# A four-layer graph network on eight cores: first-layer inputs also given turned, contiguous loads, low parts on GpSimd, and a new written order

## The chip, the cores and the metric

The kernel runs on the 8 cores of one Trainium2 chip. Each core works on its own 16 of the 128 graphs and no core waits for another. The metric is the device time of the slowest core in microseconds (us); a lower number is better. Engines are called PE (TensorE matmul), PEld (TensorE weight load), ACT (ScalarE), DVE (VectorE), POOL (GpSimd) and SP (SyncE, which issues the transfers here).

## What is computed

128 graphs of 128 nodes with 256 features (float32) and one shared 128 x 128 adjacency matrix go through four layers, each followed by a residual and a layer norm:

```
x = layernorm(x + L0(x))   # 8-head attention masked by adj, projection w_proj, inner layer norm added: o + ln(o)
x = layernorm(x + L1(x))   # 8-head attention with biases bq, bk, bv, bo, masked by adj
x = layernorm(x + L2(x))   # norm_adj @ (x @ weight) + bias
x = layernorm(x + L3(x))   # A = adj @ x, C = A + b;  max over features of relu(A_j + (C - A)_i)
```

The products are taken at close to float32 accuracy: each operand is split into a high part (a cast to the fp32r type) and a low part (operand minus high part), and three products hi*hi, hi*lo and lo*hi are added up in PSUM.

## The kernel before

A core has 8 pairs of graphs (`NB = 2`). A unit of work is one attention layer of one pair: `("A", p)` is the first layer of pair p, `("B", p)` the second; `attention_units` (L52) puts A0, A1, A2 first, then B0, A3, B1, A4, ... and at the end B5, B6, B7. Layers 3 and 4 of a pair follow two to six steps after its B unit. Nothing is scheduled by a program: each engine has a list of calls, written out by hand for the first three units, as a function `step(u)` for units 3 to 13 (L552 for PE, L850 for ACT, L1188 for DVE, L1392 for POOL), and written out again for the last units. An engine runs its list in order and waits at a semaphore where a call needs one, with everything behind it on that engine waiting too.

One unit goes like this. `transpose_input` (L337) has PE transpose the pair's 128 x 256 inputs in four products of 128 x 128 into one PSUM bank. ACT casts that bank to `xT_hi` (`input_hi`, L699), DVE subtracts to get `xT_lo` (`input_lo`, L1002), which frees the bank. PE makes q, k and v (`project` L351, `project_v` L372) with 12 products each and ACT saves them (`save_q`, `save_k`, `save_v`). PE puts the mask into four score banks (`score_mask` L388; ACT writes one of the four itself, `seed_scores`) and adds the scores of 16 heads (`score` L400). DVE takes row maxima (`row_max` L1009), ACT the 16 exponentials with their sums (`exps` L728), DVE inverts the sums (`invert` L1015), POOL scales the probabilities in four operations of 128 x 512 (`scale_probs` L1348), PE transposes them (`probs_transpose` L416), ACT saves them (`save_probs` L747), and PE multiplies by v (`values`) and by the output weights (`output`). DVE and POOL add the residual and do the norms. PSUM has four banks for scores and a ring of four that every other product takes in turn (`take_bank` L312): a bank is free again when its reader has finished.

All loads are issued by SP from one list (L656 to L672), in this order: x of pair 0, the q weights, `adj`, the k and v weights, the output weights of layer 1, x of pair 1, four short column loads for the biases, the rows `b_proj` and `b_last` (one DRAM row read for all 128 partitions), x of pair 2, the four weights of layer 2 with the row `gamma` among them, the third layer's weights, and two more rows. `x` and the weights move as runs of 1 KB, since a partition takes 256 values from each of two places in DRAM. ACT splits each weight block as it lands (`split_weights` L693), DVE makes its low part (L995). At the start ACT's list (L793) is: xT_hi of unit 0, split q, split k, save q, split v, split out, save k. DVE makes the masks from `adj` (`make_masks` L969). PE runs five products on zeros before the first transpose and three behind it (`keep_warm`).

## Time and profile before

| | us |
|---|---|
| median of 3 runs (242.01 to 243.25) | 243.17 |
| the profiled execution | 245.66 |
| span of its slowest core (core 1) | 243.9 |
| spans of its eight cores | 238.4 to 243.9 |
| busy on core 1: PE / ACT / DVE / POOL | 216.8 / 201.3 / 197.5 / 149.6 |

The span runs from a core's first to its last instruction; 1.76 us of the profiled execution lie around it. In 40 equal slices of the span PE is at nine tenths or more from the seventh slice (after 37 us) to the 34th, ACT from the eighth to the 34th, and the DMA engines are at six to eight tenths in the first four slices, to 24 us, and nearly idle after that. Busy times of PE are modelled from a pipeline and are not PE at its peak. Idle time of an engine is put down to what released it.

### The profile page before, as it was taken

What the parts mean: (1) busy time and instruction counts of PE and PEld (TensorE: products, weight loads), DVE (VectorE), ACT (ScalarE), POOL (GpSimd) and SP (SyncE); (2) the same over time, 40 slices, a digit from 0 to 9 for tenths busy, and PEclk for the clock granted to TensorE, in tenths of its full rate; (3) what the DMA queues carried; (4) which work ended last, traced back from release to release, by engine and by line L of the source; (5) the groups of instructions that cost most, each with busy time, mean ns of one, the idle gap of its engine ahead of it and who ended that gap; (6) DMA issues with size and microseconds to landing.
All of it is one profiled execution on the core that took longest, in us unless ns stands there. A gap on an engine that the chain in (4) does not pass through costs nothing.

```text
span 243.9 us, 6593 instructions; the slowest of 8 cores (238.4 to 243.9 us)
## 1 busy us (share of the span) xinstructions
PE 216.8 (89%) x2354; PEld 187.0 (77%) x2354; DVE 197.5 (81%) x510; ACT 201.3 (83%) x743; POOL 149.6 (61%) x159
## 2 busy tenths in 40 slices
PE   7669999999999999999999999999999999893730
PEld 2559697989798989898989798889888889772510
DVE  1435479998948896989899989998999969899985
ACT  3249999999899989998999899989999999662520
POOL 1032447474747465767597648764877396978673
PEclk9988999999999999999999999999999999999555
DMA  6878000110010001000001000010001000010012
GB/s 136 161 131 227 28 3 1 46 46 1 3 43 3 0 19 33 0 3 0 3 3 45 0 3 3 11 35 4 1 3 43 3 1 3 1 46 0 22 63 89
DMA packets 7726, 7.70 MB, mean 32 GB/s; under 512 B 519, under 2 KB 7694, under 8 KB 7694
## 3 DMA queue, kind: packets, MB, share of 16 engines
q1 hardware_dynamic: 7694, 7.28, 11.7%
q8 instruction: 19, 0.31, 0.5%
q14 instruction: 13, 0.11, 0.2%
HBM read 5.18 MB, written 2.10 MB: 30 GB/s over the span
## 4 chain that ended last, share of the span: by engine, by line
PE 30%; DVE 21%; ACT 19%; POOL 13%; issue 10%; DMA 4%; SPq 1%; POOLq 0%; DVEq 0%
ACT probs L735 11%; PE ring L368 7%; POOL probs L1352 5%; PE ring L421 5%; PE ring L446 5%; DMA stage_A<-in_L_gnn_w_proj 4%; PE scores L411 4%; PE ring L384 3%; ACT pT L749 3%; POOL rstd_I L1372 2%; PE ring L484 2%; PE ring L434 2%; DVE stats_I L1044 2%; DVE pre_sum L1085 2%; DVE neg_max L1012 1%
## 5 line engine op out<-in xcount | busy, mean ns | idle before, releaser
L1352 POOL TENSOR_TENSOR probs<-probs,inv_denom 128x512 f32<-128x512 f32 x64 | 65.7, 1047 | 58.6 <-DVE inv_denom L1018 58.6
L735 ACT ACTIVATE probs<-scores,neg_max 128x128 f32<-128x128 f32 x256 | 93.0, 421 | 0.5 <-DVE neg_max L1012 0.5
L735 ACT ACTIVATION_READ_ACCUMULATOR probs<-scores,neg_max 128x1 f32 x256 | 66.5, 260 | 0.0
L1012 DVE TENSOR_REDUCE neg_max<-scores 128x4 f32<-128x512 f32 x64 | 40.9, 682 | 5.4 <-PE scores L411 5.4
L749 ACT COPY pT<-ring 128x512 f32<-128x512 f32 x64 | 37.2, 627 | 8.2 <-PE ring L421 7.9
L421 PE MATMUL ring<-ident,probs 128*128 128x128 f32 x256 | 36.1, 276 | 3.2 <-POOL probs L1352 2.6
L421 PEld LDWEIGHTS ring<-ident,probs 128*128 128x128 f32 x256 | 28.3, 140 | 8.9 <-issue 4.5
L411 PE MATMUL scores<-kT,qT 32*128 32x128 f32 x512 | 20.6, 288 | 2.7 <-ACT kT L717 2.0
L411 PEld LDWEIGHTS scores<-kT,qT 32*128 32x128 f32 x512 | 17.1, 187 | 7.0 <-issue 6.2
L434 PE MATMUL ring<-pT,v 128*32 128x128 f32 x512 | 18.7, 277 | 0.6 <-ACT pT L749 0.6
L1018 DVE RECIPROCAL inv_denom<-denom 128x8 f32<-128x8 f32 x32 | 6.3, 198 | 14.6 <-ACT probs L735 14.4
L434 PEld LDWEIGHTS ring<-pT,v 128*32 128x32 f32 x512 | 12.4, 109 | 5.0 <-issue 2.3
L1005 DVE TENSOR_TENSOR xT_lo<-ring,xT_hi 128x512 fp32r<-128x512 f32 x16 | 10.9, 681 | 6.4 <-ACT xT_hi L701 6.4
L368 PE MATMUL ring<-xT_hi,w_hi_A 128*128 128x256 f32 x64 | 13.4, 290 | 2.0 <-ACT w_hi_A L697 2.0
L701 ACT CAST xT_hi<-ring 128x512 fp32r<-128x512 f32 x16 | 10.3, 643 | 4.8 <-PE ring L348 4.8
L1322 POOL TENSOR_TENSOR resid_C<-x_in_C,b_conv 128x512 f32<-128x512 f32 (+1 forms) x9 | 10.5, 1170 | 5.8 <-DVE x_in_C L1061 5.7
L368 PE MATMUL ring<-xT_hi,w_hi_B 128*128 128x256 f32 x64 | 13.2, 287 | 0.0
L368 PE MATMUL ring<-xT_lo,w_hi_B 128*128 128x256 f32 x64 | 12.9, 283 | 0.2 <-DVE xT_lo L1005 0.2
L484 PE MATMUL ring<-norm_adj_T,x_in_C 128*128 128x128 f32 x64 | 10.0, 299 | 3.4 <-DVE x_in_C L1061 3.4
L484 PEld LDWEIGHTS ring<-norm_adj_T,x_in_C 128*128 128x128 f32 x64 | 8.2, 199 | 6.1 <-DVE x_in_C L1061 5.3
L368 PE MATMUL ring<-xT_hi,w_lo_A 128*128 128x256 f32 x64 | 12.8, 282 | 0.0
L368 PE MATMUL ring<-xT_lo,w_hi_A 128*128 128x256 f32 x64 | 12.6, 278 | 0.0
(139 smaller groups left out, 620.1 us busy)
## 6 DMA issues: line engine op xcount, KB each, us to landing
x_in_A<-in_x SPq DMA_DIRECT2D x8, 256.0 KB, 2.8
out<-result SPq DMA_DIRECT2D x7, 256.0 KB, 2.2
stage_A<-in_L_gnn_w_qkv SPq DMA_DIRECT2D x3, 256.0 KB, 7.0
stage_A<-in_L_gnn_w_proj SPq DMA_DIRECT2D x1, 256.0 KB, 10.2
stage_B<-in_L_gnn_Wq SPq DMA_DIRECT2D x1, 256.0 KB, 9.8
stage_B<-in_L_gnn_Wk SPq DMA_DIRECT2D x1, 256.0 KB, 12.1
stage_B<-in_L_gnn_Wv SPq DMA_DIRECT2D x1, 256.0 KB, 8.6
stage_B<-in_L_gnn_Wo SPq DMA_DIRECT2D x1, 256.0 KB, 10.9
```

The lines of the kernel that those rows point to most:

```text
L368: last = mm(to[:, oc * NB * P:(oc + 1) * NB * P], w[:, c, cols], x[:, c, :], start=(n == 0), stop=(n == len(terms) - 1))
L411: last = mm(scores[g][:, at:at + P], qT[u % 2][rows, c, b, :], kT[u % 2][rows, c, b, :], start=False, stop=end, skip_group_check=u > 0 and ...
L421: last = tr(to[:, g * P:(g + 1) * P], probs[u % 2][:, b, c * GROUPS + g, :], ident[:])
L434: last = mm(to[g * HD:(g + 1) * HD, at:at + P], v[u % 2][:, b, h * HD:(h + 1) * HD], pT[u % 2][:, b, c, g * P:(g + 1) * P], start=True, st ...
L446: last = mm(to[:, b * D:(b + 1) * D], x[:, c, b, :], w[:, c, :], start=(n == 0), stop=(n == len(terms) - 1))
L484: last = mm(to[:, at:at + P], x_in("C", p)[:, b, c * P:(c + 1) * P], norm_adj_T[:], start=True, stop=True)
L735: last = nc.scalar.activation(probs[s][:, b, h, :], scores[g][:, slot * P:(slot + 1) * P], ACT.Exp, bias=neg_max[s][:, g, slot:slot + 1], ...
L749: nc.scalar.copy(pT[u % 2][:, n // FC, n % FC, :], bank(f"pT{n}", u)[:]).then_inc(emptied_sem(f"pT{n}", u), 1)
L1005: tt(xT_lo[s][:].rearrange("p c t -> p (c t)"), bank("xT", u)[:], xT_hi[s][:].rearrange("p c t -> p (c t)").bitcast(F32), ALU.subtract).th ...
L1012: nc.vector.tensor_reduce(neg_max[u % 2][:, g, :], scores[g][:].rearrange("p (n k) -> p n k", k=P), AX_X, ALU.max, negate=True).then_inc(m ...
L1322: tt(resid(s, p)[:, of], x_in(s, p)[:, of], everywhere(bias)[:, of], ALU.add).then_inc(resid_ready[s], 1)
L1352: tt(probs_, probs_, by, ALU.mult).then_inc(probs_ready[b * FC + c], 1)
```

## The change

- `x` of a pair is given a second time, with features on the partitions (`x_turned`). For A units ACT makes `xT_hi` and POOL `xT_lo` from that copy. PE transposes only for B units, and an A unit takes no bank for its input.
- `input_lo` of A units is a POOL operation on two SBUF operands, ahead of the residual additions in the step before; DVE keeps it for B units.
- The host lays out x, the output, the weights and the bias rows so that a partition's part of a transfer is contiguous: 2 KB for x, `x_turned` and one weight block, 4 KB for two blocks of layer 2. The bias rows and columns come as two tensors repeated on the host, so that the four column loads, their transpose and the row loads go.
- SP's order: `x_turned` 0, the weights q, k, v, `x_turned` 1, `adj`, the output weights, first rows, x 0, two blocks of layer 2, `x_turned` 2, two blocks, later rows, x 1, the third layer's weights. x and `x_turned` have two buffers each, where x had three.
- Eight warm-up products stand in a row.
- The written order of PE, ACT, DVE and POOL is new throughout, within the same steps and with the same operations apart from those named.

```diff
-INPUTS = 3
+INPUTS = 2
 LEAD = 3
-WARM_UP = 5
-STILL_WARM = 3
+WARM_UP = 8
...
-        stage = {s: sb(f"stage_{s}", [P, FC, width]) for s, width in (("A", 4 * D), ("B", 4 * D), ("conv", D))}
+        stage = {s: sb(f"stage_{s}", [P, blocks, FC, D]) for s, blocks in (("A", 4), ("B", 4), ("conv", 1))}
...
-        column_rows = sb("column_rows", [7, P])
-        columns_7 = sb("columns_7", [P, 8])
-        b_proj = sb("b_proj", [P, D])
...
+        first_rows = sb("first_rows", [P, 2, D])
+        later_rows = sb("later_rows", [P, 3 * D + 8])
+        b_proj, b_last = first_rows[:, 0, :], first_rows[:, 1, :]
+        gamma, b_attn, b_conv = (later_rows[:, n * D:(n + 1) * D] for n in range(3))
...
+        x_turned = [sb(f"x_turned{n}", [P, FC, NB * P]) for n in range(INPUTS)]
...
+        def xT_lo_ready(u):
+            return (input_lo_ready, units[u][1] + 1) if units[u][0] == "A" else emptied("xT", u)
...
-
-            def keep_warm(products):
-                for _ in range(products):
-                    mm(scores[0][:], warm_up[:, 0:P], warm_up[:], start=True, stop=True)
-
-            keep_warm(WARM_UP)
+            for _ in range(WARM_UP):
+                mm(scores[0][:], warm_up[:, 0:P], warm_up[:], start=True, stop=True)
...
-                if layer == "A":
-                    pe.wait_ge(x_loaded[p % INPUTS], 16 * (p // INPUTS + 1))
-                else:
-                    pe.wait_ge(normed["A"], p + 1)
+                pe.wait_ge(normed["A"], p + 1)
...
-                if part == 0:
-                    pe.wait_ge(xT_hi_ready, u + 1)
+                pe.wait_ge(xT_hi_ready, u + 1)
...
-            transpose_input(0)
-            keep_warm(STILL_WARM)
             project(0, 0, "q")
             project(0, 1, "k")
             score_mask(0)
             score(0, 0)
             score(0, 1)
             score(0, 2)
-            transpose_input(1)
             score(0, 3)
-            spread_columns()
-            transpose_graph()
-            project_v(0)
             project(1, 1, "k")
             project(1, 0, "q")
+            project_v(0)
             project_v(1)
...
+            def load_turned(p):
+                if p >= INPUTS:
+                    sp.wait_ge(input_lo_ready, p - INPUTS + 1)
+                sp.dma_start(x_turned[p % INPUTS][:], a["x_turned"][p]).then_inc(x_turned_loaded[p % INPUTS], 16)
...
+            load_turned(0)
+            load_block_a(0, "q_A")
+            load_block_a(1, "k_A")
+            load_block_a(2, "v_A")
+            load_turned(1)
+            sp.dma_start(adj[:], a["adj"]).then_inc(adj_loaded, 16)
+            load_block_a(3, "out_A")
+            sp.dma_start(first_rows[:], a["first_rows"]).then_inc(first_rows_loaded, 16)
             load_x(0)
-            for n, (src, dst, _, _, name, _) in enumerate(weight_blocks[:BLOCKS_A]):
-                sp.dma_start(dst, src).then_inc(weights_loaded[name], 16)
-                if n == 0:
-                    sp.dma_start(adj[:], a["adj"]).then_inc(adj_loaded, 16)
+            sp.dma_start(stage["B"][:, 0:2], a["w_B"][:, 0:2]).then_inc(weights_loaded["qk_B"], 16)
+            load_turned(2)
+            sp.dma_start(stage["B"][:, 2:4], a["w_B"][:, 2:4]).then_inc(weights_loaded["vo_B"], 16)
+            sp.dma_start(later_rows[:], a["later_rows"]).then_inc(later_rows_loaded, 16)
             load_x(1)
...
+            sp.dma_start(stage["conv"][:, 0], a["w_conv"]).then_inc(weights_loaded["conv"], 16)
...
             def input_hi(u):
-                act.wait_ge(*filled("xT", u))
-                nc.scalar.copy(xT_hi[u % 2][:].rearrange("p c t -> p (c t)"), bank("xT", u)[:]).then_inc(xT_hi_ready, 1)
+                s = u % 2
+                if units[u][0] == "A":
+                    p = units[u][1]
+                    act.wait_ge(x_turned_loaded[p % INPUTS], 16 * (p // INPUTS + 1))
+                    if u >= 2:
+                        act.wait_ge(*filled("v", u - 2))
+                    nc.scalar.copy(xT_hi[s][:], x_turned[p % INPUTS][:]).then_inc(xT_hi_ready, 1)
+                else:
+                    act.wait_ge(*filled("xT", u))
+                    nc.scalar.copy(xT_hi[s][:].rearrange("p c t -> p (c t)"), bank("xT", u)[:]).then_inc(xT_hi_ready, 1)
...
-                act.wait_ge(*filled("columns", 0))
-                nc.scalar.mul(bq_scaled[:], bank("columns", 0)[:, 0:2], ATT_SCALE)
-                nc.scalar.copy(columns_7[:, 0:7], bank("columns", 0)[:, 0:7]).then_inc(emptied_sem("columns", 0), 1)
-                act.wait_ge(*emptied("columns", 0))
-
...
             input_hi(0)
             split_weights(0, 1)
             split_weights(1, 2)
+            split_weights(2, 3)
             save_q(0)
-            split_weights(2, 3)
-            split_weights(3, 4)
             save_k(0)
             input_hi(1)
-            save_columns()
+            split_weights(3, 4)
+            exps(0, 0, 0)
+            exps(0, 0, 2)
+            save_k(1)
+            exps(0, 0, 1)
             exps(0, 0, 3)
...
-                if is_unit(u + 1, "A"): input_lo(u + 1)
...
+            def input_lo(u):
+
+                p, s = units[u][1], u % 2
+                pool.wait_ge(xT_hi_ready, u + 1)
+                tt(xT_lo[s][:], x_turned[p % INPUTS][:], xT_hi[s][:].bitcast(F32), ALU.subtract).then_inc(input_lo_ready, 1)
...
 
             def step(u):
+                if is_unit(u - 4, "B"): inverse_root("C", u - 4)
                 if is_unit(u - 1, "B"): scale_probs(u - 1, 0, 0)
+                if is_unit(u - 1, "A"): scale_probs(u - 1, 1, 0)
+                if is_unit(u - 1, "A"): scale_probs(u - 1, 1, 1)
+                if is_unit(u - 2, "B"): inverse_root("B", u - 2)
                 if is_unit(u - 1, "B"): scale_probs(u - 1, 0, 1)
+                if is_unit(u - 6, "B"): inverse_root("D", u - 6)
                 if is_unit(u - 2, "A"): inverse_root("I", u - 2)
-                if is_unit(u - 1, "A"): scale_probs(u - 1, 1, 0)
+                if is_unit(u + 1, "A"): input_lo(u + 1)
                 if is_unit(u - 1, "B"): scale_probs(u - 1, 1, 0)
-                if is_unit(u - 1, "A"): scale_probs(u - 1, 1, 1)
                 if is_unit(u, "B"): residual_b(u)
+                if is_unit(u - 2, "B"): residual_c(u - 2)
+                if is_unit(u - 4, "B"): save_pool_lo(u - 4)
                 if is_unit(u - 1, "B"): scale_probs(u - 1, 1, 1)
...
+        "w_A": np.stack([chunked(w_qkv[:, n * D:(n + 1) * D]) for n in range(3)] + [chunked(given["L0_gnn_w_proj"])]),
...
+                 "x_turned": x[c].transpose(0, 4, 3, 1, 2).reshape(-1, P, FC, NB * P), **shared} for c in range(CORES)]
```

Where rows moved, on three engines. First ACT at the start of the program, before:

```order
L701 ACT_TABLE_LOAD
L701 CAST xT_hi<-ring 128x512
L697 CAST w_hi_A<-stage_A 128x2x256 x2
L707 ACTIVATE qT<-ring 128x512
L697 CAST w_hi_A<-stage_A 128x2x256 x2
L717 COPY kT<-ring 128x512
L701 CAST xT_hi<-ring 128x512
```

and now:

```order
L672 ACT_TABLE_LOAD
L672 CAST xT_hi<-x_turned 128x512
L663 CAST w_hi_A<-stage_A 128x2x256 x3
L681 ACTIVATE qT<-ring 128x512
L691 COPY kT<-ring 128x512
L672 CAST xT_hi<-x_turned 128x512
L663 CAST w_hi_A<-stage_A 128x2x256
```

The split of the v weights now stands ahead of the saving of q, and that of the output weights behind the saving of k. Second, PE from the end of the first two projections, before (L397 puts the mask in, L411 are the scores, L348 the transposes of unit 1's input, L461 the bias columns):

```order
L397 MATMUL scores<-mask_A,ident_bf 128x512 x4
L411 MATMUL scores<-kT,qT 128x128 x12
L348 MATMUL ring<-ident,x_in_A 128x128 x4
L411 MATMUL scores<-kT,qT 128x128 x4
L461 MATMUL ring<-ident,column_rows 128x7
L333 MATMUL ring<-ident,adj 128x128
L335 MATMUL ring<-ident,row_scaled 128x128
```

and now:

```order
L345 MATMUL ring<-xT_hi,w_lo_A 128x256 x2
L374 MATMUL scores<-mask_A,ident_bf 128x512 x4
L388 MATMUL scores<-kT,qT 128x128 x16
L345 MATMUL ring<-xT_hi,w_hi_A 128x256 x2
L345 MATMUL ring<-xT_lo,w_hi_A 128x256 x2
```

The sixteen score products follow on the mask at once; nothing stands among them. Third, POOL around the step of unit 7 (B2), before (the two `probs` rows at the top are the end of unit 6, those below the start of unit 7's own):

```order
L1352 TENSOR_TENSOR probs<-probs,inv_denom 128x512 x2
L1322 TENSOR_TENSOR resid_B<-x_in_B,b_attn 128x512
L1372 TENSOR_TENSOR rstd_B<-var_eps_B,minus_half 128x2
L1322 TENSOR_TENSOR resid_C<-x_in_C,b_conv 128x512
L1358 TENSOR_TENSOR pool_lo<-x_in_D,pool_hi 128x512
L1352 TENSOR_TENSOR probs<-probs,inv_denom 128x512 x2
```

and now:

```order
L1325 TENSOR_TENSOR probs<-probs,inv_denom 128x512 x2
L1345 TENSOR_TENSOR rstd_B<-var_eps_B,minus_half 128x2
L1290 TENSOR_TENSOR xT_lo<-x_turned,xT_hi 128x512
L1295 TENSOR_TENSOR resid_B<-x_in_B,later_rows 128x512
L1295 TENSOR_TENSOR resid_C<-x_in_C,later_rows 128x512
L1331 TENSOR_TENSOR pool_lo<-x_in_D,pool_hi 128x512
L1325 TENSOR_TENSOR probs<-probs,inv_denom 128x512 x2
```

One operation more, `xT_lo` of the next A unit, stands between the last scaling of one unit and the first of the next.

## Rows read from the trace of the kernel before

**Rows 1.** Spans of the cores, with the mean granted clock of PE.

```profile
core 0: 240.3 us, clock 0.955
core 1: 243.9 us, clock 0.953
```

**Rows 2.** Row maxima of cores 0, 1 and 3: count, durations in ns, first and last start.

```profile
L1012 DVE TENSOR_REDUCE neg_max<-scores x12: 679/681/693, 14.4 to 37.5; 128x4 f32<-128x512 f32 x12
...
L1012 DVE TENSOR_REDUCE neg_max<-scores x10: 680/681/692, 17.2 to 39.8; 128x4 f32<-128x512 f32 x10
...
L1012 DVE TENSOR_REDUCE neg_max<-scores x12: 679/681/691, 12.2 to 35.4; 128x4 f32<-128x512 f32 x12
```

**Rows 3.** Stretches of core 1: length; busy PE, PEld, DVE, ACT, POOL; clock, DMA.

```profile
103.00:128.30 25.30, 24.81 (x292) 22.28 (x292) 22.41 (x58) 24.24 (x93) 17.38 (x18) 1.00 0.01 2
128.30:153.80 25.50, 24.96 (x292) 22.44 (x292) 23.53 (x61) 24.30 (x93) 18.01 (x18) 1.00 0.04 12
153.80:180.00 26.20, 25.85 (x299) 23.59 (x300) 24.16 (x62) 24.69 (x94) 19.11 (x19) 1.00 0.04 12
200.00:243.90 43.90, 26.71 (x226) 21.39 (x219) 37.98 (x111) 21.87 (x68) 31.91 (x35) 0.78 0.09 31
```

**Rows 4.** Waits of core 1 from 50 to 180 us: total, times, longest.

```profile
POOL probs L1352 <- DVE inv_denom L1018: 35.0, 21, 3.3
...
ACT pT L749 <- PE ring L421: 6.4, 11, 0.9
```

**Rows 5.** The chain of core 1 in order of time: start, length, what.

```profile
3.22 10.25 DMA stage_A<-in_L_gnn_w_proj
```

**Rows 6.** Timeline of core 1's start: start, length, engine, line, operation.

```profile
10.55 0.42 DVE L972 TENSOR_SCALAR mask_A<-adj 128x512 bf16<-128x512 f32 x1
...
11.22 0.22 DVE L975 CAST ident_bf<-ident 128x128 bf16<-128x128 f32 x1
...
11.74 1.04 PE L397 MATMUL scores<-mask_A,ident_bf 128*128 128x512 bf16 x4
...
14.74 0.95 PE L411 MATMUL scores<-kT,qT 32*128 32x128 f32 x24 [1.97 <-ACT kT L717]
...
15.62 0.66 PE L348 MATMUL ring<-ident,x_in_A 128*128 128x128 f32 x4
...
17.17 1.29 DVE L1012 TENSOR_REDUCE neg_max<-scores 128x4 f32<-128x512 f32 x2 [3.01 <-PE scores L411]
```

**Rows 7.** Timelines of core 0 and of core 3: products of the first projections.

```profile
8.30 0.63 PE L368 MATMUL ring<-xT_lo,w_hi_A 128*128 128x256 f32 x2
...
7.88 0.39 PE L368 MATMUL ring<-xT_lo,w_hi_A 128*128 128x256 f32 x2
```

**Rows 8.** Two single microseconds of core 1, columns as in Rows 3.

```profile
6.00:7.00 1.00, 0.70 (x5) 0.53 (x4) 0.90 (x2) 0.26 (x1) 0.00 (x0) 1.00 0.97 284
...
12.00:13.00 1.00, 0.78 (x4) 0.16 (x2) 0.27 (x2) 0.18 (x1) 0.55 (x1) 1.00 0.97 61
```

**Rows 9.** Timeline of PE on core 1 in the stream: transposes of an A unit.

```profile
98.21 0.60 PE L348 MATMUL ring<-ident,x_in_A 128*128 128x128 f32 x4
98.64 1.04 PE L421 MATMUL ring<-ident,probs 128*128 128x128 f32 x8
```

**Rows 10.** Groups by shape, 78.2 to 153.8 us: count, busy us, mean ns, idle before.

```profile
L1358 POOL TENSOR_TENSOR pool_lo<-x_in_D,pool_hi 128x512 fp32r<-128x512 f32 x2 | 2.6, 1298 | 0.0
...
L1061 DVE TENSOR_SCALAR x_in_D<-z_C,mean_var_C,rstd_C 128x256 f32<-128x256 f32 x6 | 4.2, 738 | 0.6 <-POOL rstd_C L1372 0.6
L1005 DVE TENSOR_TENSOR xT_lo<-ring,xT_hi 128x512 fp32r<-128x512 f32 x6 | 4.1, 679 | 0.0
L1061 DVE TENSOR_SCALAR x_in_C<-z_B,mean_var_B,rstd_B 128x256 f32<-128x256 f32 x6 | 2.2, 410 | 0.0
```

**Rows 11.** Timeline of POOL on core 1 in a B step, idle before in brackets.

```profile
128.41 1.27 POOL L1322 TENSOR_TENSOR resid_C<-x_in_C,b_conv 128x512 f32<-128x512 f32 x1 [0.61 <-DVE x_in_C L1061]
...
132.09 2.04 POOL L1352 TENSOR_TENSOR probs<-probs,inv_denom 128x512 f32<-128x512 f32 x2 [1.15 <-DVE inv_denom L1018]
```

561 lines of the change are left out of this document (268 added, 293 removed).

## The prediction

> **What bounds the kernel now.** I read the spans of the cores first, then each core's first row maximum, then the busy times of the stretches, the waits, and at last the start instruction by instruction.
>
> The cores end at different times because they start at different times. Core 0 spans 240.3 us and core 1 243.9 [rows 1], and their first row maxima start at 14.4 and 17.2 [rows 2]. The difference is 225.9 on the one and 226.7 on the other. So about 226.3 us follow the first row maximum wherever it falls, and a microsecond won or lost ahead of it is one at the end. The metric is the slowest core's. The profiled execution took 245.66, its span 243.9, so 1.76 lie around the span. The median of 243.17 is 2.49 less: its slowest core began its row maxima at about 243.17 - 1.76 - 226.3 = 15.1 us. The profiled core 1 was a late starter, and the sum below is the same for both: a difference against 245.66, carried over to 243.17.
>
> Behind the start, two engines are full at once. In the period from 103.0 to 128.3 us PE is busy 24.81 of 25.30 and ACT 24.24; in the next, 24.96 and 24.30 of 25.50 [rows 3]. DVE has 23.53 there and POOL 18.01. From 103 to 180 us ACT is idle for 1.06, 1.20 and 1.51 us, 3.77 together. What ends ACT's waits is mostly PE: 6.4 us in eleven waits for transposed probabilities [rows 4]. POOL stands still for 35.0 us in 21 waits for inverted sums, so it has time, but each wait ends at an operation that PE needs next. From 200 us on, DVE is the full one: 37.98 of 43.9 us, beside 26.71 on PE [rows 3].
>
> **The start.** On core 1 the last load that mattered was the output weights of layer 1, issued at 3.22 and landed 10.25 later, at 13.47 [rows 5]. ACT's list had their split ahead of saving k. The first row maximum began 3.70 later, at 17.17 [rows 6]. Now ACT needs only the v weights there, but `adj` is sixth in the queue where it was third, and the mask waits for it. The bytes up to and including `adj` are five transfers of 256 KB and one of 64 KB, the same 1,344 KB that used to lie up to the output weights. Behind `adj` come the masks (0.89 from 10.55 to 11.44), four mask products (1.04) and sixteen scores: 0.95 for the first three quarters, so 1.27 [rows 6]. That is 3.2 instead of 3.70, since the 0.66 of transposes between the scores goes. A core that is late by its loads therefore gains 0.5 if they land as before.
>
> A core that isn't late by its loads can gain more. Core 0 ran its first projections at 0.63 us a pair and core 3 at 0.39 [rows 7], and core 3 started 2.2 us earlier. The eight warm-up products in a row may put every core on the faster rate: 2.2 + 0.66 = 2.9 at best. Losing is possible too: if `adj` meets a slow stretch of the queue, I allow 1.0. For the slowest of eight cores I take 1.5, between the late and the unhurried core.
>
> Runs of 2 KB in place of 1 KB: the rows show 284 GB/s at a share of 0.97 with 1 KB runs, and a few microseconds later 61 GB/s at the same share [rows 8]. What makes the queue slow is not the run length alone. The price of a run is thus bounded by nothing below, and above by the whole slow stretch; it is inside the 1.5. The Trainium skill (DMA: Bandwidth & Descriptors, Specifications) asks for 512 B or more per transfer to reach line rate, which 1 KB met; by that rule the longer runs give nothing. The row at 284 agrees with it, the row at 61 it doesn't explain.
>
> The queue carries about 0.6 MB more before it is done (x twice, bias rows repeated), 2.1 us at 284 GB/s. It falls on the third layer's weights and x 1, last in the queue. The probabilities and scores of units 0 and 1 cover it; I cost it at nothing, and at 2.1 without that cover.
>
> **The long middle.** An A unit's four transposes run for 0.60 us, and PE's next instruction starts 0.43 after them [rows 9]. Six A units follow the first row maximum (A2 to A7), so PE gets back 6 x 0.43 = 2.6 us. PE is at 98% and ACT has 1.06 or more idle in each period, so ACT can follow. I take 2.6. The ends: nothing, if ACT's own order holds it; and 7.4, if the new order removed all of ACT's idle time (3.77 in 77 us, over some 150 us).
>
> DVE loses 0.68 per A unit [rows 10], which is worth nothing while PE and ACT are fuller. POOL takes it up at about 1.30, by `pool_lo`, the same subtraction of two SBUF tiles [rows 10]. It stands where POOL in a B step waits 0.61 for `x_in_C` and then 1.15 for the sums [rows 11]: 1.76 of slack for 1.30. I cost it at nothing; without that cover it is 1.30 a unit. Queued behind it are the residuals of layers 2 and 3, `pool_lo` and the next scalings, and PE waits for the scalings. The Trainium skill (GPSIMD Engine Reference, Engine selection) puts elementwise work on VectorE, GpSimd being about twice as slow with two inputs. The rows agree, 1.30 to 0.68, and by the rule the move would cost 0.62 a unit if both were equally needed. They aren't, until the slack is gone.
>
> **The end.** The operations of the tail are the same in another order. DVE enters it with five subtractions (3.4 us) fewer behind it, but PE and ACT paced it until then. I take 0.5, between a loss of 2 and a gain of 2 (the 5.9 us that DVE idles there would bound more).
>
> **Sum.** 1.5 + 2.6 + 0.5 = 4.6. 245.66 becomes 241.1, and the median 243.17 becomes **238.6 us**.
>
> **Rivals.**
> - *The new order closes ACT's gaps* (0.15). The faster rate on every core (2.6), half of ACT's idle time beside PE's share (5.0) and the tail (2.0): 9.6, so 233.6. For it: every ACT wait of 6.4 us is one for PE. Against: the gaps differ from period to period, and an order closes some and opens others.
> - *The loads decide and nothing about them improves* (0.12). The start stays: 243.17 - 3.1 = 240.1. For it: the same 1,344 KB, and the slow stretch in the rows. By the skill's rule on 512 B above this would be the case.
> - *ACT holds the period* (0.09). Its work is the same, 24.24 of 25.30; if its idle time comes from its own order, PE's 2.6 shows as idle PE. Only 0.9 of the start remains: 242.3, within what a measurement can tell.
> - *POOL becomes late* (0.07). In a B step `xT_lo` needs 1.30 of 1.76. DVE's row maxima end the wait for the sums; if the new order inverts them 0.5 us earlier, the slack is gone and every further delay goes to PE. An operation of DVE on SBUF tiles also takes longer beside POOL: `x_in_D` 738 ns, `x_in_C` 410 [rows 10]. At 1.30 in each of six units, 7.8, with 1.5 won at the start and PE's 2.6 lost to the wait: 249.5 in full, and 245.6 if half the units pay. For it: POOL's waits end at what PE needs. Against: 35.0 us of them.
>
> **How the numbers follow.** The forecast has 0.57; its own range is 236.5 to 240.5. For 8 in 10 I leave out POOL's case, half of the large gain and part of ACT's: 234.0 to 242.2. A measurement of this kernel can tell about 0.5%, 1.2 us, from no change. Faster by more than that: the forecast, the large gain, the loads and a little of ACT's case, 0.85; within it, 0.08; slower, 0.07.
>
> **What would show it.** The first row maximum: 13 to 14 us on the slowest core, and the v weights or `adj` as the last load ahead of it. The time from it to the end: near 223 in place of 226.3. Periods near 24.9 with PE's idle time no larger than now and ACT's below 1.06. `xT_lo` on POOL near 1.30, and POOL's waits for inverted sums shorter by about that, with PE's waits for scaled probabilities as small as now. The forecast is wrong if the time behind the first row maximum has not fallen, or if PE idles more in the periods.

## The result, and the profile after

The changed kernel takes 241.95 us, the median of 20 runs (241.60 to 242.68); the kernel before 243.50 in 20 runs beside them (242.01 to 256.57). The ratio is 0.9938, with a 95% interval of 0.9918 to 0.9959: faster by 1.5 us (the ratio leaves out executions in the slower state of the chip, such as the 256.57). The forecast was 238.6, 4.6 less than before. The direction and the range (234.0 to 242.2) held; the size did not: a third of it came.

The spans of the cores lie closer together than in [rows 1], 238.9 to 240.4 us:

```profile
core: us from the first to the last instruction, mean granted TensorE clock
core 0: 239.4 us, clock 0.966
...
core 4: 238.9 us, clock 0.968
...
core 6: 240.4 us, clock 0.959
core 7: 240.0 us, clock 0.959
```

Three places cut a core's time into stages: the first row maximum of unit 0, that of unit 3 (B0) and that of unit 13 (B5). On core 0 of the kernel before, the timeline of DVE has them here (start, length, instruction, in brackets the idle time ahead and what ended it):

```profile
14.36 1.29 DVE L1012 TENSOR_REDUCE neg_max<-scores 128x4 f32<-128x512 f32 x2 [3.05 <-PE scores L411]
...
49.40 0.69 DVE L1012 TENSOR_REDUCE neg_max<-scores 128x4 f32<-128x512 f32 x1
...
173.89 0.68 DVE L1012 TENSOR_REDUCE neg_max<-scores 128x4 f32<-128x512 f32 x1
```

and on core 0 of the changed kernel here:

```profile
12.44 1.89 DVE L984 TENSOR_REDUCE neg_max<-scores 128x4 f32<-128x512 f32 x3 [2.21 <-PE scores L388]
...
49.30 1.27 DVE L984 TENSOR_REDUCE neg_max<-scores 128x4 f32<-128x512 f32 x2
...
172.11 1.89 DVE L984 TENSOR_REDUCE neg_max<-scores 128x4 f32<-128x512 f32 x3 [0.22 <-PE scores L388]
```

The same three rows on all eight cores, as medians in us:

| | before | after | |
|---|---|---|---|
| first row maximum (slowest core) | 14.0 (17.2) | 12.4 (12.7) | -1.6 |
| from there to unit 3 | 35.1 | 36.9 | +1.8 |
| unit 3 to unit 13, five periods | 124.6 | 122.8 | -1.8 |
| unit 13 to the end | 66.5 | 67.3 | +0.8 |

So the start came about as forecast, and the time behind it did not fall: 226.2 before, 227.0 after. On cores 6 and 7 of this execution the end is another 1.1 longer at a lower mean clock. The median core's span fell by 0.8 (240.2 to 239.4), that of the slowest, which sets the metric, by 3.5 in these two executions: there is no late starter now.

The busy times of the three stages on core 0, of before and then of after (columns: stretch, its length, busy time and instructions of each engine, granted clock, share and rate of the DMA engines):

```profile
14.40:49.40 35.00, 33.45 (x369) 29.23 (x371) 27.22 (x66) 33.87 (x134) 16.79 (x17) 1.00 0.24 55
49.40:173.90 124.50, 121.66 (x1428) 109.33 (x1439) 107.69 (x273) 117.45 (x447) 82.77 (x83) 1.00 0.03 11
173.90:240.20 66.30, 48.87 (x468) 40.76 (x468) 57.93 (x161) 44.03 (x155) 46.78 (x51) 0.84 0.07 25
```

```profile
12.40:49.30 36.90, 34.81 (x408) 30.14 (x409) 27.99 (x69) 34.97 (x134) 23.51 (x23) 1.00 0.30 76
49.30:172.10 122.80, 119.04 (x1380) 106.15 (x1392) 106.74 (x271) 116.25 (x446) 86.82 (x88) 1.00 0.06 19
172.10:239.40 67.30, 47.20 (x464) 38.54 (x458) 60.04 (x158) 43.15 (x153) 45.15 (x49) 0.88 0.07 25
```

DVE gave four `xT_lo` to POOL in the middle stage (2.7 us by [rows 10]), and its busy time fell by only 0.95; in the last stage, which has none of them, it rose by 2.1. Some of its operations have become longer. The costliest groups show which (columns: line, engine, operation, shapes, count, busy time and mean ns of one, idle time before). Of before, two of the groups, and then of after:

```profile
L1052 DVE TENSOR_SCALAR var_eps_C<-mean_var_C 128x2 f32<-128x2 f32 x7 | 2.3, 328 | 0.2
...
L1052 DVE TENSOR_SCALAR var_eps_A<-mean_var_A 128x2 f32<-128x2 f32 x8 | 1.4, 169 | 0.3
```

```profile
L1024 DVE TENSOR_SCALAR var_eps_C<-mean_var_C 128x2 f32<-128x2 f32 x7 | 4.0, 574 | 0.2
L1024 DVE TENSOR_SCALAR var_eps_B<-mean_var_B 128x2 f32<-128x2 f32 x7 | 3.6, 509 | 0.2
L1024 DVE TENSOR_SCALAR var_eps_A<-mean_var_A 128x2 f32<-128x2 f32 x8 | 2.9, 365 | 0.3
...
L1024 DVE TENSOR_SCALAR var_eps_I<-mean_var_I 128x2 f32<-128x2 f32 x8 | 1.4, 170 | 0.3
```

`var_eps` adds 1e-5 to two variances a partition (six times, in the last units, to one). Undisturbed that takes 0.17 us. All 43 take 15.7 us now, 12.8 before, and 7.3 if none were disturbed. The longest stands ahead of unit 3's row maxima. There POOL, DVE and ACT read:

```profile
46.78 1.34 POOL L1290 TENSOR_TENSOR xT_lo<-x_turned,xT_hi 128x512 fp32r<-128x512 f32 x1 [0.77 <-ACT xT_hi L672]
48.09 1.27 POOL L1295 TENSOR_TENSOR resid_B<-x_in_B,later_rows 128x512 f32<-128x512 f32 x1
```

```profile
48.09 1.30 DVE L1024 TENSOR_SCALAR var_eps_A<-mean_var_A 128x2 f32<-128x2 f32 x1
49.30 1.87 DVE L984 TENSOR_REDUCE neg_max<-scores 128x4 f32<-128x512 f32 x3
```

```profile
50.01 0.37 ACT L709 ACTIVATE probs<-scores,neg_max 128x128 f32<-128x128 f32 x1 [1.84 <-DVE neg_max L984]
```

The short operation begins with `resid_B` on POOL and ends when that ends; the row maxima stand behind it, and ACT idles for 1.84 us, its longest wait behind the start. The Trainium skill (SBUF — State Buffer, SBUF: two separate sides) says that DVE and GpSimd share one pair of SBUF ports: a DVE operation in a two-port mode, or with two inputs in SBUF, and a GpSimd operation take turns there, and whichever starts first holds it for its whole instruction. The row agrees, to the end of the POOL operation.

### The profile page after: what moved, and what is told of

It is laid out like the page before. It is cut to its first block, busy times and chain, and to the rows that moved or that the text cites. A ratio compares the mean times of both kernels' runs of the same rounds, so it can differ in the third digit from the quotient of the medians.

```text
span 240.4 us, 6514 instructions; the slowest of 8 cores (238.9 to 240.4 us)
## 1 busy us (share of the span) xinstructions
PE 213.4 (89%) x2306; PEld 183.3 (76%) x2321; DVE 198.0 (82%) x502; ACT 200.2 (83%) x742; POOL 159.3 (66%) x167
## 4 chain that ended last, share of the span: by engine, by line
PE 31%; ACT 30%; DVE 24%; issue 7%; POOL 5%; DMA 1%; DVEq 0%; POOLq 0%
ACT probs L709 19%; PE ring L345 8%; PE ring L423 5%; PE scores L388 5%; PE ring L398 4%; ACT pT L723 4%; POOL probs L1325 3%; DVE neg_max L984 3%; PE ring L361 2%; PE ring L411 2%; PE scores L374 2%; ACT oT_hi L727 2%; DVE stats_C L1016 2%; DVE stats_D L1016 2%; DVE result L1033 2%
## 5 line engine op out<-in xcount | busy, mean ns | idle before, releaser
L723 ACT COPY pT<-ring 128x512 f32<-128x512 f32 x64 | 39.3, 683 | 5.4 <-PE ring L398 5.3
L398 PE MATMUL ring<-ident,probs 128*128 128x128 f32 x256 | 35.9, 277 | 3.3 <-POOL probs L1325 1.9
L411 PE MATMUL ring<-pT,v 128*32 128x128 f32 x512 | 18.5, 277 | 1.6 <-ACT pT L723 1.5
L388 PEld LDWEIGHTS scores<-kT,qT 32*128 32x128 f32 x512 | 15.8, 186 | 5.0 <-issue 4.0
L388 PE MATMUL scores<-kT,qT 32*128 32x128 f32 x512 | 18.9, 283 | 0.0
L1290 POOL TENSOR_TENSOR xT_lo<-x_turned,xT_hi 128x512 fp32r<-128x512 f32 x8 | 10.4, 1296 | 10.5 <-ACT xT_hi L672 10.5
L411 PEld LDWEIGHTS ring<-pT,v 128*32 128x32 f32 x512 | 12.6, 109 | 5.5 <-ACT pT L723 2.9
L345 PE MATMUL ring<-xT_hi,w_hi_A 128*128 128x256 f32 x64 | 14.2, 305 | 0.6 <-ACT w_hi_A L663 0.6
L345 PE MATMUL ring<-xT_lo,w_hi_A 128*128 128x256 f32 x64 | 13.6, 296 | 0.1
L345 PE MATMUL ring<-xT_hi,w_hi_B 128*128 128x256 f32 x64 | 13.3, 289 | 0.0
L345 PE MATMUL ring<-xT_hi,w_lo_A 128*128 128x256 f32 x64 | 13.3, 290 | 0.0
L995 DVE TENSOR_TENSOR oT_lo<-ring,oT_hi 128x512 fp32r<-128x512 f32 (+1 forms) x17 | 11.2, 658 | 2.3 <-ACT oT_hi L727 1.6
L762 ACT COPY pooled<-ring 128x512 f32<-128x512 f32 (+1 forms) x9 | 5.6, 620 | 8.6 <-PE ring L475 8.6
L345 PE MATMUL ring<-xT_hi,w_lo_B 128*128 128x256 f32 x64 | 12.7, 279 | 0.0
L1331 POOL TENSOR_TENSOR pool_lo<-x_in_D,pool_hi 128x512 fp32r<-128x512 f32 (+1 forms) x9 | 10.7, 1188 | 2.8 <-ACT pool_hi L745 2.8
```

The lines of the kernel that those rows point to most:

```text
L345: last = mm(to[:, oc * NB * P:(oc + 1) * NB * P], w[:, c, cols], x[:, c, :], start=(n == 0), stop=(n == len(terms) - 1))
L388: last = mm(scores[g][:, at:at + P], qT[u % 2][rows, c, b, :], kT[u % 2][rows, c, b, :], start=False, stop=end, skip_group_check=u > 0 and ...
L398: last = tr(to[:, g * P:(g + 1) * P], probs[u % 2][:, b, c * GROUPS + g, :], ident[:])
L411: last = mm(to[g * HD:(g + 1) * HD, at:at + P], v[u % 2][:, b, h * HD:(h + 1) * HD], pT[u % 2][:, b, c, g * P:(g + 1) * P], start=True, st ...
L723: nc.scalar.copy(pT[u % 2][:, n // FC, n % FC, :], bank(f"pT{n}", u)[:]).then_inc(emptied_sem(f"pT{n}", u), 1)
L995: tt(some_graphs(oT_lo[u % 2], u, part), of_graphs("o", u, part), some_graphs(oT_hi[u % 2], u, part).bitcast(F32), ALU.subtract).then_inc( ...
```

## The experiments

Eighteen kernels ran, each beside the kernel before on its chip (its median there was 243.1 to 244.0). "Stages" are the four lines of the table above, medians of eight cores.

| run | edit | median | ratio to before (95%) | stages |
|---|---|---|---|---|
| e1 | the changed kernel again | 242.20 | 0.9946 (0.9915 to 0.9976) | 12.2, 36.9, 122.8, 67.3 |
| e5 | old order, xT_lo on DVE | 243.48 | 1.0016 (0.9993 to 1.0040) | 13.4, 35.8, 124.1, 66.5 |
| e2 | old order, xT_lo on POOL | 247.51 | 1.0175 (1.0131 to 1.0219) | 13.7, 35.0, 129.2, 66.5 |
| e18 | e2, xT_lo behind rstd_B | 245.72 | 1.0072 (1.0040 to 1.0104) | 13.7, 35.0, 127.3, 66.5 |
| e3 | xT_lo on DVE, late | 249.35 | 1.0267 (1.0217 to 1.0317) | 12.4, 38.7, 127.9, 67.2 |
| e16 | xT_lo on DVE, early | 244.88 | 1.0045 (1.0011 to 1.0079) | 12.3, 37.4, 125.0, 67.2 |
| e4 | four more products | 242.94 | 1.0003 (0.9974 to 1.0032) | 12.2, 36.9, 123.9, 67.2 |
| e6 | unit 3's row maxima first | 241.58 | 0.9914 (0.9883 to 0.9946) | 12.1, 35.5, 123.7, 67.2 |
| e7 | old lists of the end | 240.55 | 0.9883 (0.9848 to 0.9918) | 12.4, 36.9, 122.8, 66.0 |
| e8 | without var_eps | 235.70 | 0.9687 (0.9655 to 0.9719) | 12.2, 35.9, 120.9, 64.2 |
| e9 | var_eps by a reduction | **236.12** | 0.9671 (0.9640 to 0.9702) | 12.2, 35.8, 121.2, 64.4 |
| e10 | e9's edit in the kernel before | 242.92 | 0.9955 (0.9922 to 0.9987) | 13.3, 35.1, 123.9, 66.2 |
| e11 | runs of 1 KB | 243.57 | 0.9985 (0.9951 to 1.0019) | 13.1, 36.9, 122.8, 67.2 |
| e12 | e6, e7 and e9 | 238.06 | 0.9761 (0.9716 to 0.9806) | 11.9, 35.5, 122.1, 65.3 |
| e13 | e4 and e9 | 237.25 | 0.9729 (0.9691 to 0.9767) | 11.9, 35.8, 122.3, 64.3 |
| e14 | e2 and e9 | 246.20 | 1.0105 (1.0071 to 1.0139) | 13.6, 35.0, 128.5, 66.2 |
| e15 | e3 and e9 | 247.41 | 1.0145 (1.0109 to 1.0181) | 12.1, 39.5, 127.5, 65.6 |
| e17 | e16 and e9 | 240.40 | 0.9856 (0.9812 to 0.9901) | 12.4, 37.4, 122.7, 65.4 |

**The same again (e1).** It is the measure for e2 to e4, which share its chip.

> The changed kernel once more, as the measure for the other three on the same chip. Expected: 241.6 to 242.7 us as in its twenty runs, first row maxima at 11.8 to 12.7 us on every core, 36.9 us from the first row maximum of unit 0 to that of unit 3, periods of 25.0, and 67.3 from unit 13's row maximum to the end.

**The parts: order, transposes, POOL.** e2 takes the old written order of all four engines. What the change adds or takes away stays: no transposes of given inputs, loads, `input_lo` of A units on POOL (in a step behind the A unit's last two scalings).

> The changed kernel with the written order of the kernel before on PE, ACT, DVE and POOL; given turned inputs, loads, eight warm-up products and low parts on POOL stay. Theory A (taking the transposes out is what shortens a period; the new order only loses: 1.8 us from unit 0 to unit 3, 0.8 from unit 13 to the end): the periods stay near 25.0, the stretch from unit 0 to unit 3 returns to about 35, the end to 66.5, and the time is about 239.4. Theory B (ACT is full, PE's saving shows as idle PE, and the new order is what shortens the periods): the periods are 25.5 again and the time is 242.5 to 244.

Neither came: not 239.4, and worse than theory B, 247.51. The last three periods are 26.4, where the kernel before had 25.0 to 26.0, so the old order isn't simply the old time. e5 tells the two parts apart. It is e2 with the subtraction on DVE at its old places, in a step behind the statistics of the B unit:

```diff
                 if is_unit(u - 2, "B"): statistics("B", u - 2)
+                if is_unit(u + 1, "A"): input_lo(u + 1)
```

> As the run with the old order, and the low parts of the given inputs on DVE at their old place too: what is left of the change is the turned input without transposes, the loads and the eight warm-up products. Theory A (in the old order PE's 0.43 for each first-layer unit is won, and POOL's part was what cost 1.4 us a period there): periods of 25.1 and a time of 240 to 241.5. Theory B (no single engine sets the old period, the loop through ACT, DVE, POOL and PE does, and the transposes lay beside it): periods of 25.4 to 25.6, the start's gain alone, and 242 to 243.5.

By its time it is theory B: 243.48, and from the first row maximum to the end 226.4 against 226.2 before, with 24 products taken off PE. This zero is a balance. The five periods are 0.5 shorter (all of it in the first two), and the way to unit 3 is 0.7 longer. Ahead of unit 3's row maxima stands the subtraction, which now has both operands in SBUF in place of one in a PSUM bank. On core 0 of the kernel before and then of e5:

```profile
48.70 0.69 DVE L1005 TENSOR_TENSOR xT_lo<-ring,xT_hi 128x512 fp32r<-128x512 f32 x1
```

```profile
48.43 1.54 DVE L978 TENSOR_TENSOR xT_lo<-x_turned,xT_hi 128x512 fp32r<-128x512 f32 x1
```

In e5 a scaling runs on POOL beside it. So the first two periods and the way to unit 3 do not price the transposes alone. The last three periods do, on the five cores on which the subtraction lasts 0.68 to 0.69 there. (On cores 4, 5 and 7 it lasts 1.8 once or twice, and each such period is 1.0 to 1.1 longer.) **With the old order, taking eight transposes out of these three periods is worth nothing**: 76.5 us before, 76.6 in e5. The profile's share of PE hardly shows that the products are gone. The stretches below are these periods of e5 on core 0 (PE column: busy time and products):

```profile
97.30:123.10 25.80, 25.33 (x300) 22.84 (x303) 23.21 (x60) 24.60 (x94) 17.86 (x18) 1.00 0.07 22
123.10:148.70 25.60, 24.69 (x291) 22.15 (x288) 23.56 (x61) 24.21 (x92) 18.60 (x19) 1.00 0.04 13
148.70:173.90 25.20, 24.29 (x284) 21.95 (x283) 23.15 (x61) 23.52 (x90) 18.21 (x19) 1.00 0.03 12
```

PE still reads 98, 96 and 96% busy, where the kernel before has 98, 97 and 97. Of the 0.86 us that eight transposes take by [rows 9], 0.37 is missing from PE's busy time (74.31 in place of 74.68). From e5 to e2, the subtraction alone moves to POOL, and the ratio rises by 1.6%, 3.9 us. The waits of e2 from 98 to 177 us say where (who waits for whom: us in total, times, longest):

```profile
DVE x_in_C L1033 <- POOL rstd_B L1345: 3.9, 3, 1.3
PEld ring L454 <- DVE x_in_C L1033: 3.8, 3, 1.4
...
ACT probs L709 <- DVE neg_max L984: 2.6, 3, 1.0
```

The longest wait is 1.3 us, the length of a subtraction: the second layer's `rstd_B` stands behind it on POOL. e18 moves the subtraction behind that root:

```diff
-                if is_unit(u + 1, "A"): input_lo(u + 1)
                 if is_unit(u, "B"): residual_b(u)
...
                 if is_unit(u - 2, "B"): inverse_root("B", u - 2)
+                if is_unit(u + 1, "A"): input_lo(u + 1)
```

> The old written order with the low parts on POOL behind rstd_B, not ahead of it. Theory A (in the old order POOL's 1.30 us delayed the second layer's root, for which DVE's x_in_C waited 3.9 us in three periods, and through it PE's product with norm_adj_T and the row maxima): that wait falls below 1, periods to 25.3 to 25.7 and the time to 242.5 to 244. Theory B (the scalings behind the subtraction are what PE misses): periods stay at 26.0 or more, 246 to 248.

The wait of `x_in_C` for `rstd_B` no longer stands among the waits, and 1.0% comes back, 2.5 us of the 3.9. But 245.72 lies between the theories, and the last periods of 26.0 to 26.1 fit theory B. For the rest, 1.4 us, the trace of e18 has a candidate: the subtraction now begins on POOL just ahead of `x_in_C` on DVE.

```profile
97.50 1.28 POOL L1290 TENSOR_TENSOR xT_lo<-x_turned,xT_hi 128x512 fp32r<-128x512 f32 x1
```

```profile
97.56 1.68 DVE L1033 TENSOR_SCALAR x_in_C<-z_B,mean_var_B,rstd_B 128x256 f32<-128x256 f32 x2
```

The two operations of `x_in_C` take 1.68 us there, and in three more steps, where e2 and e5 have 0.73 to 0.74. No run takes this wait out by itself, so that it is the 1.4 is argued and not shown.

**xT_lo on DVE in the new order.** e3 puts it behind the first three row maxima of the step, e16 ahead of them and, at the start, behind the masks.

> The changed kernel with the low parts of the given inputs made by DVE again, behind the first three row maxima of the step. Theory A (POOL's subtraction keeps small DVE operations on SBUF waiting, 1.3 us at var_eps of unit 1 ahead of unit 3's row maxima): var_eps there falls to 0.2, ACT's wait of 1.84 at 48 us falls to about 0.6, and the time to about 241. Theory B (POOL's part in it costs nothing, DVE has 5.4 us more to do): the same wait stays and the time is 242 to 243.

> The changed kernel with the low parts of the given inputs on DVE, now ahead of the row maxima they stood behind: at the start behind the masks, in the steps behind the third layer's input (x_in_C). In the first run that moved them back PE waited for them (2.3 us in three periods), so that run priced the place too. Theory A (DVE's time is on the loop): a period is 25.4 to 25.7, 0.4 to 0.7 above the changed kernel's, and the time 244 to 246. Theory B (the place was all): periods of 25.0 and 241.5 to 243.

e3 fell outside both theories, by its place: from 101 to 178 us PE waited for the subtraction.

```profile
PEld ring L345 <- DVE xT_lo L978: 2.3, 3, 1.1
...
PE ring L345 <- DVE xT_lo L978: 1.7, 3, 0.9
```

e16 has none of that, and by its time it is theory A: 244.88, 2.4 (by the ratios) to 2.9 (by the medians) above the changed kernel. ACT now waits for row maxima; on core 0, from 98 to 175 us:

```profile
ACT probs L709 <- DVE neg_max L988: 3.9, 3, 1.7
```

where the changed kernel has 1.2 in three waits. But the cores of e16 differ, and their difference says what the time is. The subtraction on DVE begins 0.07 us behind `resid_B` on POOL. On core 0 the subtraction then waits for `resid_B`, on core 4 `resid_B` for the subtraction (the step ahead of A6; POOL and DVE of core 0, then of core 4):

```profile
122.71 1.29 POOL L1297 TENSOR_TENSOR resid_B<-x_in_B,later_rows 128x512 f32<-128x512 f32 x1
122.78 1.77 DVE L978 TENSOR_TENSOR xT_lo<-x_turned,xT_hi 128x512 fp32r<-128x512 f32 x1
```

```profile
121.94 1.89 POOL L1297 TENSOR_TENSOR resid_B<-x_in_B,later_rows 128x512 f32<-128x512 f32 x1
122.01 0.69 DVE L978 TENSOR_TENSOR xT_lo<-x_turned,xT_hi 128x512 fp32r<-128x512 f32 x1
```

A period with a subtraction of 1.77 is 26.2 us long, the same period with one of 0.69 is 25.1, and the changed kernel has 24.9 to 25.0. On cores 4 and 7, where it does not wait in any of the five, the five periods add up to 123.3 to 123.4; with one wait (cores 2 and 3) to 124.4, with two (the other four) to 125.5; the changed kernel has 122.8. So where nothing waits, the subtraction back on DVE costs 0.5 to 0.6 in the five periods and 0.6 up to unit 3, and each wait for POOL adds 1.1. On the slowest cores, which set the time, the larger part of what the move is worth is that this wait is not there.

**Four more products (e4)** go into the bank of an A unit's q projection, ahead of it.

```diff
+                if layer == "A" and what == "q":
+                    for n in range(FC * NB):
+                        tr(to[:, n * P:(n + 1) * P], ident[:], ident[:])
```

> The changed kernel with four more products of 128 x 128 on PE ahead of the q projection of each first-layer unit, into the bank that the projection then overwrites. They change no result. Theory A (PE sets the period): a period is longer by 0.43 to 0.6, 25.5, and the time 2.6 to 3.5 higher, near 245. Theory B (ACT sets it): the period stays at 25.0 and the time within 0.5.

Between the two: 242.94, 0.7 above e1, 1.1 in the five periods. The last three are 25.4 in place of 24.9 to 25.0, the first two are the same to 0.01. In this order four products are worth 0.33 to 0.43, in three of five periods: there PE comes near to setting the pace.

**DVE's waits.** e6 moves one call, `statistics("A", 1)` in unit 3's step, behind the first three row maxima.

> The changed kernel with one DVE call moved: in unit 3's step the statistics of unit 1 stand behind the first three row maxima of unit 3. Theory A (the 1.84 us that ACT waits at 48 us are the wait of the row maxima behind var_eps, which itself waits for POOL, and everything behind is shifted by it): the wait falls below 0.3 and the end comes 1.5 to 1.8 earlier, 240.4. Theory B (the loop catches up by itself, or unit 1's norm is then late for PE): less than 0.5.

Unit 3 comes 1.4 earlier, and the next period is 24.1 in place of 23.2. The time is 241.58, 0.4 to 0.6 less (against 241.95 and e1): the loop catches up, theory B. e8 leaves `var_eps` out. (Its expectation says 39 operations; there are 43, and 7.3 us undisturbed.)

> The changed kernel without var_eps: the addition of 1e-5 to the variances is left out, and POOL takes the root of the variance itself. DVE has 39 short operations fewer, 16 us of recorded time, 6.6 at their undisturbed 0.17. Theory A (the time in which a short DVE operation on SBUF stands behind a POOL operation lies on the loop): 0.3 us or more less in each period and 3 to 5 in all, 237 to 239. Theory B (the waits are hidden): within 1.

235.70, below theory A. e9 keeps the sum and changes the kind of operation; the third value of each triple is set to 1e-5 once:

```diff
-        mean_var = {s: sb(f"mean_var_{s}", [P, NB, 2]) for s in norm_of}
+        mean_var = {s: sb(f"mean_var_{s}", [P, NB, 3]) for s in norm_of}
...
-                ts(var_eps[s][:, of], mean_var[s][:, of, 1], EPS, None, ALU.add).then_inc(var_ready[s], 1)
+                nc.vector.tensor_reduce(var_eps[s][:, of], mean_var[s][:, of, 1:3], AX_X, ALU.add).then_inc(var_ready[s], 1)
```

> The changed kernel with 1e-5 added to the variances by a reduction over two neighbouring values on DVE, in place of the addition of a constant: the same number of operations at the same places, of a kind that no row shows waiting for POOL (row maxima and statistics keep their length beside POOL). Theory A (of the 6.3 us that came from leaving the operation out, most was its standing behind POOL operations): the operations last 0.2 us each and the time is 236.5 to 238.5. Theory B (it was the operation itself and its two semaphores, 43 times): 240.5 to 242.

236.12: 2.4% faster than the changed kernel, 3.3% faster than the kernel before, and it computes the whole reference. That is 0.4 below theory A's range and all but the whole gain of e8, so the price was the wait and not the operation. Its groups, and the place ahead of unit 3's row maxima with `resid_B` beginning on POOL at the same instant:

```profile
L1026 DVE TENSOR_REDUCE var_eps_A<-mean_var_A 128x2 f32<-128x4 f32 x8 | 1.3, 157 | 0.3
L1026 DVE TENSOR_REDUCE var_eps_C<-mean_var_C 128x2 f32<-128x4 f32 x7 | 1.1, 158 | 0.2
```

```profile
47.83 1.27 POOL L1299 TENSOR_TENSOR resid_B<-x_in_B,later_rows 128x512 f32<-128x512 f32 x1
```

```profile
47.83 0.16 DVE L1026 TENSOR_REDUCE var_eps_A<-mean_var_A 128x2 f32<-128x4 f32 x1
47.91 1.88 DVE L986 TENSOR_REDUCE neg_max<-scores 128x4 f32<-128x512 f32 x3
```

0.16 beside POOL in place of 1.30. The Trainium skill (VectorE: DVE Perf Modes, The perf-mode tier table) lists a reduction as having the plain mode alone; with its rule on the shared ports above, it holds no port that POOL needs, which these rows bear out.

The same edit in the kernel before (e10):

> The same reduction in the kernel before. Theory A (the loop through DVE and POOL is what sets the old period too; var_eps has 12.8 us there, 7.3 undisturbed): periods 0.2 to 0.5 shorter and 240 to 241.5. Theory B (the new order alone made DVE's waits count): within 1 of the kernel before.

242.92, nearer to theory B: the five periods go from 124.6 to 123.9. The waits were there too, and hardly counted. With e14 and e17 four combinations have run with and without the reduction. It gives 1.1 in the kernel before, 1.3 to 1.7 with the old order and the move, 4.5 with the new order and xT_lo on DVE, 5.8 to 6.1 with both. So it is mostly the new order that makes these waits count.

**The reduction with the other edits.** e13 adds e4's products, e14 takes the old order, e15 and e17 put xT_lo on DVE (late, early).

> The reduction in place of the constant's addition, and the four more products of 128 x 128 on PE for each first-layer unit. Theory A (with DVE's waits gone PE sets the period, 24.2 us busy of 24.3): the full length of the four products appears, 0.45 to 0.6 a period in all five, 2.5 to 3.5 in all against the kernel with the reduction alone, 238.7 to 239.6. Theory B (a loop of waits still sets it): 0.34 or less a period, in the last three only, below 237.3.

> The reduction together with the old written order on four engines, low parts on POOL. Theory A (POOL's subtraction cost the old order 0.7 to 1.3 us a period through the port, at DVE's short operations): periods fall from 26.4 to 25.0 to 25.5 and the time to 241 to 243. Theory B (it cost it by POOL's own time, 1.30 us between scalings that PE waits for): periods stay at 26.0 or more and the time at 245 to 247.

> The reduction, with the low parts of the given inputs on DVE as in the run that moved them back. Theory A (DVE's time is on the loop even without its waits): 24.3 becomes 24.9 or more and the time is at least 3 above that of the reduction alone, 239 to 243. Theory B (DVE was late only by its waits, and has room now): within 1.5, below 237.6.

> The same with the reduction for var_eps. Theory A (DVE's time is on the loop even without its waits): 2 to 4 us above the reduction alone, 238 to 240. Theory B (DVE has room once it doesn't wait for POOL): within 0.7 of it, 235.5 to 236.8, and moving the low parts to POOL was worth nothing by itself.

e13: 237.25, 1.1 above e9; 0.4 in each of the last three periods, which are 24.7, 24.8 and 25.0, and nothing in sum in the first two. In e9 PE is busy for all but 0.12 and 0.13 us of two of its periods on core 0:

```profile
95.80:120.10 24.30, 24.18 (x294) 22.08 (x292) 21.28 (x57) 23.68 (x92) 18.59 (x19) 1.00 0.08 23
120.10:144.40 24.30, 24.17 (x294) 22.11 (x292) 22.01 (x59) 23.84 (x92) 19.08 (x20) 1.00 0.04 13
```

With the waits gone the products show nearly their full length (theory A), and only in the last three periods (theory B's condition): the whole is below theory A's 2.5 to 3.5 and just within theory B's 237.3. In sum it is no more than in e4. e14 is theory B at 246.20 (last periods 25.8 to 26.4): in the old order the subtraction cost mostly POOL's own time in POOL's queue, not the waits of `var_eps`. e17 is at 240.40, 4.3 above e9 and more than theory A said. It does not price DVE's time without waits, as was meant: in the last two A steps the subtraction itself waits for `resid_B` (1.77 us in all), on every core at least once. A period with that wait is 25.3, one without it 24.3, as in e9. Of the 4.3, 1.5 lie in the five periods, 1.6 ahead of unit 3 and 1.0 behind unit 13, where no such subtraction is left; where the 1.6 and the 1.0 come from is open. e15, above both theories, repeats e3's wait for its place.

**Start and end.** e11 gives x, the turned x and the weights as runs of 1 KB.

> The changed kernel with x, the turned x and the weights as runs of 1 KB again, in the same order of loads. Theory A (the longer runs are why the cores' first row maxima lie between 11.8 and 12.7 us and no longer between 12.2 and 17.2): they spread over 2 us or more again and the median rises by 1 to 2. Theory B (the order of the loads and the eight products did it): spread under 1 us, time within 0.5 of the changed kernel.

Theory A: first row maxima at 12.5 to 14.6 us in place of 11.8 to 12.7, and 243.57, which can't be told from the kernel before. In the prediction the 512 B rule of the Trainium skill (DMA: Bandwidth & Descriptors, Specifications) stood for no gain from longer runs; here 2 KB against 1 KB is 0.9 to 1.1 us by the ratios and 1.4 to 1.6 by the medians, and the spans of the cores lie 2.0 us apart with 1 KB and 1.3 to 1.4 with 2 KB, as medians of the executions. The measured time decides. e7 takes the old lists behind the last step:

> The changed kernel with the hand-written lists behind the last step taken from the kernel before, on all four engines. Theory A (the new lists of the end lose what the traces show, 67.3 against 66.5 from unit 13's row maximum): 0.7 less, 241.4. Theory B (the old lists fit only the state in which the old steps leave the engines): 0 to 1 more.

240.55, theory A and more: the new lists of the end lose 1.2 in the last stage and 1.4 to 1.7 in the medians. With the reduction that turns round (e12):

> The changed kernel with the reduction, the old lists of the end, and unit 3's row maxima ahead of unit 1's statistics. If the three add up with what they gave alone (reduction 4 to 5, end 1.5, row maxima 0.5): 235 to 236. If the reduction already removes what the other two gain: 236.5 to 238.

238.06, 1.9 above e9 and above both forecasts: its middle and its end are each 0.9 longer. Which of the two edits does that was not separated. An order of calls is good for one set of lengths.

## Why the prediction missed, step by step

- **The start: 1.5 forecast for the slowest of eight cores, 1.6 measured** on the median core; 4.5 on the late starter of the profiled execution. With the old order and the new loads (e2, e5, e14, e18) the median core starts at 13.4 to 13.7, so the new order gives some 1.2. The kernel before started at 14.0 here, and with e9's edit (e10) at 13.3, so what the loads, the turned input and the warm-up gave the median core lies within what executions differ by. Of the loads, the prediction bounded the longer runs by nothing below; they are worth 0.6 on the median core and 1.9 on the slowest (e11).
- **The middle: 2.6 forecast as six A units by 0.43 of PE.** This is the step that failed. From the first row maximum to unit 13, the stretch that it stands for, nothing was won: 159.7 before, 159.6 after, since the 1.8 of the five periods was lost ahead of unit 3; that the time behind the first row maximum has not fallen is one of the signs of being wrong that the prediction names. The reason failed too. In the last three periods of the old order eight transposes are worth nothing (e5); in the new order four products a unit are worth 1.1 in all (e4, e13). The prediction read "PE is at 98%" as "PE sets the period". In the old order PE was 96 to 98% busy with the products and without them; the ends of its products are modelled, and more than half of the time given back stayed in that column as busy time. In the new order PE nearly sets the last three periods (0.33 to 0.43 of 0.43) and not the first two.
- **DVE's 0.68 an A unit "worth nothing while PE and ACT are fuller".** Where the subtraction lasts its 0.68, this nearly held in the last three periods (within 0.15 in e16, and no longer in e17); in the first period and ahead of unit 3 it cost 0.6 each (e16). What the prediction did not see is that the subtraction, once both operands lie in SBUF, waits on DVE for POOL's operations: 1.1 us a time, and the period grows by about as much (e16, e5). The move to POOL is worth 2.4 to 2.9 in the new order, on the slowest cores mostly for this reason.
- **POOL "costed at nothing".** This failed as well. At 1.30 us each the operation was sized right. The prediction named the residuals, `pool_lo` and the scalings behind it and left out the roots; in the old order it cost 3.9 us, 2.5 of them through `rstd_B` (e2, e18). The new order puts it behind that root. Its second price is DVE's short operations, which stand while POOL's run. The prediction had the rows (`x_in_D` 738 ns, `x_in_C` 410, [rows 10]) and used them only as a remark in a rival. Taking these waits away gave the largest gain of all runs here: 6 us (e8, e9). The second price was there before as well, so 6 us is not what the move cost; it is what the kernel pays with the move and the new order in place.
- **From unit 0 to unit 3: not forecast, 1.8 lost.** 1.4 of it is unit 3's row maxima behind `var_eps`, of which 0.9 comes back in the next period (e6).
- **The end: 0.5 forecast, 0.8 lost**, by the order of the new lists (e7).
- **The rivals.** What happened is none of them alone. (The first rival counts the faster start as 2.6, the section on the start as 2.9; nothing hangs on it.) "ACT holds the period" had the time (242.3) by luck: ACT is idle for 0.6 to 1.3 us in each of the last three periods of the changed kernel, and four products on PE lengthen them. "POOL becomes late" had the mechanism, at another place and a smaller size.

Order and move belong together. Against the kernel before: neither 1.0016, the move alone 1.0175, the order alone 1.0045, both 0.9938. Undone one at a time, each looks worth more than the whole change. (In the first and the third of these the subtraction on DVE has its waits for POOL, which the kernel before, with one operand in PSUM, did not have.)

Open stay why the first two periods don't feel four products, where e17 loses 2.6 us outside the five periods, and what the eight warm-up products, the order of the loads and two buffers for x in place of three gave by themselves.

## What to carry to other kernels

A busy share near one does not say that an engine sets the pace: add a few idle products and see whether the time moves, before giving work away. When several engines hand one tile round in a loop, price what is on the loop, however idle the engine looks, and look at what will run beside an operation on its new engine. Look for the shortest operation with the largest spread of lengths (0.17 to 1.30 us here): it is standing for something, and another kind of instruction may not. And compare the cores of one execution: where the same operation stands on some and not on others, they price the wait without another run.

## What the runs showed of the hardware that was not expected

- A DVE addition of a constant to two values a partition lasts 0.17 to 1.30 us, by what POOL runs beside it. To one value it lasts 0.153 to 0.155 in the changed kernel, also beside POOL. A reduction that gives the same values lasts 0.155 to 0.161 us, at all 43 places (e9, core 0).
- A DVE subtraction of 128x512 lasts 0.64 to 0.69 us in every run where one operand lies in PSUM, and 0.67 to 1.84 where both lie in SBUF (e3, e5, e15 to e17). With the same 0.07 us between the two starts, the subtraction waits on some cores and POOL's operation on others (e16).
- Runs of 2 KB in place of 1 KB take the spread of eight cores' first row maxima from 2.1 to 0.9 us in the profiled executions, with the same bytes in the same order; the other runs with 2 KB have 0.3 to 1.7.
- Taking eight transposes out of three periods (e5, 76.6 us; they were 1.2 us busy) left PE's busy share at 97.0% (97.6% before) and the periods as long.
